# A three-stage attention and mixture-of-experts kernel: both borders of the expert stage rearranged

### What does this kernel compute?

```python
x = L0_attn_x                                     # [16, 256, 128], float32
x = layernorm(x + L0_attn(x))                     # 16 heads of 8; q and k RMS-normed per head; softmax; Wproj, bproj
x = layernorm(x + L0_ffn(x))                      # top-1 mixture of 16 experts
x = layernorm(x + L1_attn(x))                     # causal, 16 heads, keys of 8, values of 64
x = layernorm(x + L1_ffn(x))                      # 3 cycles: out += coupling * twist(out)

def L0_ffn(x):
    tokens = x.reshape(-1, 128)                   # 4096 tokens
    capacity = 320
    gate_logits = tokens @ gate_w.T
    top1 = argmax(gate_logits)
    mask = one_hot(top1)
    ranks = cumsum(mask, axis=0) - 1              # place of a token in its expert's queue
    mask = mask * (ranks < capacity)
    dispatch = tokens moved to [expert, rank]
    h = gelu(einsum('ecd,edf->ecf', dispatch, w1))        # d 128, f 512
    expert_out = einsum('ecf,efd->ecd', h, w2)
    return softmax(gate_logits)[top1] * expert_out[top1, rank]   # 0 where over capacity
```

### What was edited?

Around the experts, it does the following.

- First layer: TensorE does the ranks of the last batch but one ahead of its last context matmuls. The running slot counts are not updated after the last batch; the last slot indices are computed ahead of the fetch indices, and GpSimd's scatter waits for them alone.
- First layer's drain: 11, 4, 17 and 60 filler matmuls stand between and behind TensorE's last pieces of work.
- Expert loads: SyncE loads only the full tiles of expert 0 ahead of the border and ScalarE its short tile; expert 1 is loaded in the experts' block.
- Last expert: the short tiles go to another bank, so the full tiles are copied and stored ahead of them; the last short store is issued by ScalarE. The waits for all stores move from SyncE, ahead of the border, to GpSimd, ahead of the first gather. The first two batches of the first layer's result are loaded in the experts' block. The filler behind the experts is 12 matmuls instead of 30.
- Second layer: the first two value matmuls of batch 0 stand behind the first queries and keys and among those of batch 1, the second in another bank; the fillers are 66 and 12 instead of 60 and 10.

```diff
...
         gate_step, exp_sb, rank_ps, rank_step = (sem(n) for n in ("gate_step", "exp_sb", "rank_ps", "rank_step"))
+        last_fetch = sem("last_fetch")
         fold_ps, fold_sb, table_in = sem("fold_ps"), sem("fold_sb"), sem("table_in")
...
                 sp.wait_ge(sent[i], 16 * NB * B // 2)
-            for e in two:
-                for dram, sbuf in expert_tiles(disp_d, e, k["xe"][e]):
-                    sp.dma_start(sbuf, dram).then_inc(k["xe_in"][e], 16)
+            tiles = list(expert_tiles(disp_d, 0, k["xe"][0]))
+            for dram, sbuf in tiles[:1]:
+                sp.dma_start(sbuf, dram).then_inc(k["xe_in"][0], 16)
             for i in two:
...
                 last.then_inc(v_ps, 1)
+            def ranks(b):
+                pe.wait_ge(gate_step, b * GATE)
+                at = lambda n: ps_b[:, NB * VG + n * E:NB * VG + (n + 1) * E]
+                pe.matmul(at(0), k["tri_bf"][:, :], hot_bf[:, 0, :], start=True, stop=True)
+                pe.matmul(at(1), k["ones_bf"][:, :], hot_bf[:, 0, :], start=True, stop=False)
+                pe.matmul(at(1), k["tri_bf"][:, :], hot_bf[:, 1, :], start=False, stop=True)
+                pe.matmul(at(2), k["ones_bf"][:, :], hot_bf[:, 0, :], start=True, stop=False)
+                pe.matmul(at(2), k["ones_bf"][:, :], hot_bf[:, 1, :], start=False, stop=True)\
+                  .then_inc(rank_ps, 1)
 
...
                         last.then_inc(oT_ps, 1)
+                        if b == B:
+                            keep_awake(pe, k, ps_s[0], 11)
                     if c == CHUNKS - 1 and real(b + 1) and b != -1:
...
                         last.then_inc(attT_ps, 1)
+                        if b == B:
+                            keep_awake(pe, k, ps_s[0], 4)
                     if c == CONTEXT_AT + 3 and real(b - 1):
...
                         last.then_inc(proj_ps, 1)
+                        if b == B:
+                            keep_awake(pe, k, ps_s[0], 17)
                     if c == CHUNKS - 1 and real(b + 1):
...
                         values(b + 1)
+                    if c == CHUNKS - 1 and b == B - 1:
+                        ranks(b)
                     if c == CHUNKS - 1 and real(b):
                         context(b, p, CHUNKS - 1)
-                    if c == CHUNKS - 1 and real(b - 1):
...
+                    if c == CHUNKS - 1 and real(b - 1) and b != B - 1:
+                        ranks(b)
+                    if c == CHUNKS - 1 and b == B:
+                        keep_awake(pe, k, ps_s[0], 60)
 
...
             act.activation(below, below, ACT.Exp).then_inc(exp_sb, 1)
+            for i in two:
+                act.wait_ge(sent[i], 16 * NB * B // 2)
+            for dram, sbuf in list(expert_tiles(disp_d, 0, k["xe"][0]))[1:]:
+                act.dma_start(sbuf, dram).then_inc(k["xe_in"][0], 16)
 
...
                 s.wait()
+                if b == B - 1:
+                    return
                 s.did(dve.tensor_tensor(before[:, :], ps_b[:, NB * VG + 2 * E:NB * VG + 3 * E], before[:, :], ALU.add))
...
                 s.did(dve.scalar_tensor_tensor(moved[:, :], above[:, cols], kept_below, apart[:, :], ALU.is_lt, ALU.mult))
-                s.did(dve.scalar_tensor_tensor(k["fetch"][:, cols], above[:, cols], kept_below, picked[:, :], ALU.is_lt, ALU.mult))
+                if b < B - 1:
+                    s.did(dve.scalar_tensor_tensor(k["fetch"][:, cols], above[:, cols], kept_below, picked[:, :], ALU.is_lt, ALU.mult))
                 s.wait()
...
                 s.did(dve.tensor_tensor(sidx[p][:, :], moved[:, :], dump[:, cols], ALU.add))
-                s.end()
+                if b < B - 1:
+                    s.end()
+                else:
+                    dve.scalar_tensor_tensor(k["fetch"][:, cols], above[:, cols], kept_below, picked[:, :], ALU.is_lt, ALU.mult)\
+                       .then_inc(last_fetch, 1)
 
...
                     pool.wait_ge(ln_step, b * LN)
-                    pool.wait_ge(rank_step, b * RANK)
+                    pool.wait_ge(rank_step, b * RANK if b < B else B * RANK - 2)
                     for j in range(NB):
...
 
-def experts(nc, k, a, disp_d, eout_d):
+def experts(nc, k, a, disp_d, eout_d, x1_d):
 
...
         hT += [later[:, i * FC * CAP:(i + 1) * FC * CAP].rearrange("p (f n) -> p f n", n=CAP) for i in two]
-        ye = [sb(f"ye{i}", [P, FULL, C], FP32) for i in two]
-        y_rest = sb("y_rest", [P, C], FP32)
+        ye, y_rest, ye_out, rest_out = k["ye"], k["y_rest"], k["ye_out"], k["rest_out"]
         ps_x = pb("ps_x", [P, 512], FP32)
...
         ps_y = [pb(f"ps_y{i}", [P, 512], FP32) for i in two]
-        ye_out = [sem(f"ye_out{i}") for i in two]
-        rest_out = sem("rest_out")
         cleared, later_in, rows_set = (sem(n) for n in ("cleared", "later_in", "rows_set"))
...
 
+        def last_one(e):
+            return isinstance(e, int) and e == E - 1
+        def short_tiles(e):
+            return ps_x[:, 0:C] if last_one(e) else ps_y[1][:, FULL * C:(FULL + 1) * C]
         def rows(dram, e, first, n):
...
                     sp.dma_start(w1_sb[q][:, :], expert(w1, e + W)).then_inc(w1_in[q], 16)
-                if real(e + 4) and (not isinstance(e, int) or e + 4 >= 2):
+                if real(e + 4) and (not isinstance(e, int) or e + 4 >= 1):
                     wait_apart(sp, k, (xeT_ps, e + 3))
...
                 if real(e):
-                    wait_apart(sp, k, (y_sb, copies(he, q)))
                     full = rows(eout_d, e, 0, FULL * P).rearrange("(t p) c -> p t c", p=P)
+                    if last_one(e):
+                        sp.wait_ge(y_sb, copies(he, q) - 1)
+                    else:
+                        wait_apart(sp, k, (y_sb, copies(he, q)))
                     sp.dma_start(full, ye[p][:, :, :]).then_inc(ye_out[p], 16)
+                    if last_one(e):
+                        for b in two:
+                            sp.dma_start(k["xa"][b][:, :, :], x1_d[b * N:(b + 1) * N, :].rearrange("(j p) c -> p j c", p=P))\
+                              .then_inc(k["xa_in"][b], 16)
+                        sp.wait_ge(y_sb, copies(he, q))
                     if p == 1:
                         sp.dma_start(rows(eout_d, e - 1, FULL * P, REST), y_rest[0:REST, :]).then_inc(rest_out, 16)
-                        sp.dma_start(rows(eout_d, e, FULL * P, REST), y_rest[REST:P, :]).then_inc(rest_out, 16)
+                        if not last_one(e):
+                            sp.dma_start(rows(eout_d, e, FULL * P, REST), y_rest[REST:P, :]).then_inc(rest_out, 16)
                 if real(e) and real(e + W) and p == 1:
...
             pipelined(sp, step, 4, 0, E, W)
-            for i in two:
-                sp.wait_ge(ye_out[i], 16 * E // 2)
-            sp.wait_ge(rest_out, 32 * E // 2)
 
...
                     if p == 1:
+                        if last_one(e):
+                            last.then_inc(y_ps, 1)
                         for f in range(FC):
                             for d, half in ((1, slice(0, REST)), (0, slice(REST, P))):
-                                last = pe.matmul(ps_y[1][half, FULL * C:(FULL + 1) * C], hT[q - d][:, f, FULL * P:CAP],
+                                last = pe.matmul(short_tiles(e)[half, :], hT[q - d][:, f, FULL * P:CAP],
                                                  w2_sb[q - d][:, f, :], start=f == 0, stop=f == FC - 1)
...
             pipelined(pe, step, 2, 0, E, W, first=2)
-            keep_awake(pe, k, ps_h[0][:, 0, :], 30)
+            keep_awake(pe, k, ps_h[0][:, 0, :], 12)
 
...
             pipelined(act, step, 2, 0, E, W, first=1)
+            act.wait_ge(y_sb, copies(E // W - 1, W - 1))
+            act.dma_start(rows(eout_d, E - 1, FULL * P, REST), y_rest[REST:P, :]).then_inc(rest_out, 16)
 
...
                         at_least(dve, rest_out, 32 * half(0))
-                        dve.tensor_copy(y_rest[:, :], ps_y[1][:, FULL * C:(FULL + 1) * C]).then_inc(y_sb, 1)
+                        if last_one(e):
+                            dve.wait_ge(y_ps, E + 1)
+                        dve.tensor_copy(y_rest[:, :], short_tiles(e)).then_inc(y_sb, 1)
 
...
         eg = [sb(f"eg{i}", [P, NB, C], FP32) for i in two]
-        xa = [sb(f"xa{i}", [P, NB, C], FP32) for i in two]
+        xa, xa_in = k["xa"], k["xa_in"]
         y2 = sb("y2", [P, NB, C], FP32)
...
         w_turned = sem("w_turned")
-        fetched, xa_in = [sem(f"fetched{i}") for i in two], [sem(f"xa_in{i}") for i in two]
+        fetched = [sem(f"fetched{i}") for i in two]
         x2_step, pow2, pow3, x3_step = (sem(n) for n in ("x2_step", "pow2", "pow3", "x3_step"))
...
 
+        def values_bank(b, n):
+            return ps_d if b == 0 and n == 1 else ps_v
         def query_scores(b, c):
...
             def first_steps():
-                for b in range(3):
-                    load_x1(b)
+                load_x1(2)
                 load_queries(0)
...
```

(26 more changed lines are left out.)

### Where does the old version spend its time?

The page is one execution under the profiler, slowest core; times in us unless marked ns, Lnnn a source line. Parts: engine busy times, 40 slices in busy tenths (PEclk is TensorE's granted clock), DMA queues, the critical chain, the costliest instruction groups (busy, mean ns, idle before and its releaser), DMA issues.

```text
span 835.1 us, 19680 instructions
## 1 busy us (share of the span) xinstructions
PE 762.3 (91%) x7328; PEld 429.7 (51%) x7328; DVE 518.7 (62%) x1401; ACT 464.8 (56%) x737; POOL 312.9 (37%) x466
## 2 busy tenths in 40 slices
PE   3799999999569999799999999999999999999992
PEld 2344444443247777344655555555555555566440
DVE  6488888886511112547665787666776666636556
ACT  3698988898422221255444555444554445554675
POOL 5124334434371002344433544333453333224505
PEclk9999999999879999899999999999999999999997
DMA  5344454434155652325324554225552234222003
GB/s 184 89 117 123 131 134 124 121 99 106 32 137 154 169 143 57 95 52 109 80 45 95 108 109 102 65 59 102 109 109 68 63 76 97 59 58 57 1 1 101
DMA packets 111738, 78.06 MB, mean 93 GB/s; under 512 B 12528, under 2 KB 103088, under 8 KB 111648
## 3 DMA queue, kind: packets, MB, share of 16 engines
q1 hardware_dynamic: 106256, 70.38, 34.9%
q0 software_dynamic: 3664, 5.70, 2.8%
q10 hardware_dynamic: 1728, 0.79, 0.4%
HBM read 37.86 MB, written 13.63 MB: 62 GB/s over the span
## 4 chain that ended last, share of the span: by engine, by line
PE 36%; SPq 10%; DVE 6%; DMA 3%; issue 3%; POOL 2%; ACT 1%; ACTq 0%; DVEq 0%; POOLq 0%
PE l_ps_v L1415 7%; PE l_ps_c L1388 7%; SPq L113 4%; SPq L115 4%; PE l_ps_v L1316 4%; PE l_ps_d L1401 3%; PE l_by_query L1337 2%; DMA q_ring<-l_max_rows 2%; DVE l_rden L1970 2%; PE l_by_query L1328 2%; PE l_by_key L1370 1%; DVE l_neg_max L1958 1%; PE l_by_key L1511 1%; PE l_ps_m L1511 1%; DMA rden_d<-l_rden 1%
## 5 line engine op out<-in xcount | busy, mean ns | idle before, releaser
L1958 DVE TENSOR_REDUCE l_neg_max<-l_by_query 128x6 bf16<-128x768 f32 x125 | 119.6, 957 | 123.2 <-PE l_by_query L1341 121.3
L2238 POOL TENSOR_SCALAR_AFFINE_SELECT l_probs<-l_probs 128x512 f32<-128x512 f32 x128 | 88.0, 687 | 197.6 <-ACT l_probs L1664 197.3
L541 ACT ACTIVATE l_probs<-l_ps_s,minus_bound 128x1024 f32<-128x1024 f32 x128 | 137.7, 1122 | 9.0 <-PE l_ps_s L398 7.8
L1664 ACT ACTIVATE l_probs<-l_by_key 128x768 f32<-128x768 f32 x128 | 103.7, 810 | 66.2 <-PE l_by_key L1373 61.9
L1388 PE MATMUL l_ps_c<-l_probs,l_values 128*64 128x256 f32 (+1 forms) x1024 | 112.4, 341 | 0.0
L1388 PEld LDWEIGHTS l_ps_c<-l_probs,l_values 128*64 128x64 f32 x1024 | 62.5, 137 | 39.2 <-issue 20.2
L413 PE MATMUL l_ps_o<-l_probs,l_vpad 128*32 128x256 f32 x1024 | 82.0, 393 | 0.4 <-ACT l_probs L541 0.4
L1685 ACT ACTIVATE l_values<-l_ps_v 128x512 f32<-128x512 f32 x64 | 38.2, 597 | 66.6 <-PE l_ps_v L1316 64.1
L1316 PE MATMUL l_ps_v<-w_v,l_xT 128*128 128x512 f32 x128 | 72.0, 645 | 0.1
L1415 PE MATMUL l_ps_v<-w_o,l_ctx 128*128 128x128 f32 x512 | 65.8, 282 | 0.0
L2246 POOL DMA_INDIRECT l_eg<-eout_d,fetch x32 | 35.4, 1107 | 76.4 <-POOLq L943 68.8
(11 more groups left out here) (292 smaller groups left out, 1407.1 us busy)
## 6 DMA issues: line engine op xcount, KB each, us to landing
l_rrep<-rden_d SPq DMA_DIRECT2D x32, 512.0 KB
q_ring<-l_parts SPq DMA_DIRECT2D x192, 64.0 KB
k_ring<-l_parts SPq DMA_DIRECT2D x180, 64.0 KB
w_both<-in_L_ffn_w_dram SPq DMA_DIRECT2D x32, 256.0 KB, 3.3
disp_d<-zeros SPq DMA_DIRECT2D x8, 320.0 KB, 4.1
l_xin<-in_L_attn_x_dram SPq DMA_DIRECT2D x16, 128.0 KB, 2.5
l_xr<-in_L_attn_x_dram SPq DMA_DIRECT2D x16, 128.0 KB, 2.6
x_d<-l_x SPq DMA_DIRECT2D x16, 128.0 KB, 2.7
```

Of the source, the lines that this page charges most:

```text
L541: act.activation(probs[c % RING][:, :], ps_s[c % 2][:, :], ACT.Exp, bias=k["minus_bound"][:, :], scale=SCALE).then_inc(probs_sb, 1)
L1664: act.activation(probs[c % P_RING][:, :, 0:N + P], by_key[:, :, 0:N + P], ACT.Exp, scale=SCALE).then_inc(p_sb, 1)
L1958: dve.tensor_reduce(neg_max[:, :, half, :, h].rearrange("p a u -> p u a"), query_scores(b, c)[:, :, 0:3 * P].rearrange("p u (a q) -> p u a ...
L2238: pool.affine_select(out=corners, in_=corners, compare_op=ALU.is_ge, fill=0.0, base=0, pattern=[[0, 4], [1, P]], channel_multiplier=-1).th ...
```

### How fast was the old version?

| | before |
|---|---|
| median time, 3 runs | 831.2 us |
| profiled execution, its own time | 836.81 us |
| span of the profiled execution | 835.1 us |
| mean granted TensorE clock | 0.977 |
| TensorE busy | 762.3 us (91%) |
| VectorE busy | 518.7 us (62%) |
| ScalarE busy | 464.8 us (56%) |
| GpSimd busy | 312.9 us (37%) |

### What happened to the run time?

The edit hardly moved the run time (-0.47%).

| | before | changed |
|---|---|---|
| median time | 831.5 us (12 executions, 828.14 to 834.75) | 828.85 us (12 executions, 823.95 to 832.35) |
| ratio, 95% interval | | 0.9953, 0.9935 to 0.9972 |
| profiled execution, its own time | 836.81 us | 826.88 us |
| span of the profiled execution | 835.1 us | 825.2 us |
| mean granted TensorE clock | 0.977 | 0.986 |

The medians differ by 2.65 us and the means by 3.65; the ratio stands for 3.9 us less (0.47% of 831.5). So the gain is clear in the first set and not told apart from nothing in the second.

The account below looks back on a forecast made before the run. Single-step chains across two block boundaries were taken to set the time there, TensorE mostly waiting. Drain 3.9, gather 1.7 and values 1.1 summed to 6.7 us, taken as 6.2 after losses: 825.0 us, between 821.0 and 829.5.

Parts of the forecast that it names:

- Earlier last ranks: First layer's drain: ranks put ahead of the last context matmuls free DVE sooner for the last batch's divide, about 0.6 us.
- fewer steps and warm rank matmuls: First layer's drain: dropped steps of the last ranks and routes, and warm rank matmuls, give about 0.3 us.
- Fewer load issues ahead of the border: First border: fewer load issues ahead of the barrier, split over two queues, start TensorE about 0.5 us earlier.
- The fillers hold the clock into the experts: Drain into experts: 92 idle-time fillers hold the clock, 2.1 us on hidden matmuls plus 0.4 on transposes.
- The second border: Behind the experts: earlier last-store issue and moved barrier start the first gather sooner; 1.7 us carry to the first scores.
- an earlier issue of the last store: Behind the experts: an earlier short-tile copy and the second queue move the last store's issue by about 0.9 us.
- The barrier's 0.8: Ahead of the first gather: the barrier comes before the stores' landing, not behind it, about 0.8 us off.
- The first values in idle time: Second layer's start: first two values go into TensorE's idle time, saving 1.1 us ahead of the fifth scores.
- The rival: Fillers delay attention transposes, clock falls anyway, fillers hold up experts, thinner first scores lower it: 834 us; chance of slower 0.05.

### Why the prediction came out near the time but missed in its steps

The prediction was 825.0 us, 6.2 us less, between 821.0 and 829.5, with a chance of 0.70 for faster. The measured median was 828.85 us, 2.65 below that of the kernel before; the ratio 0.9953 stands for 3.9 us less. A second set of twelve executions of the same kernel gave 830.36 us, the ratio 0.9986 (1.2 us less, with an interval that includes no change). The direction was right in the first set; the size was too large, and that the median came to lie inside the range was in part luck. The sum ran: first border 3.9 us (shorter chain 0.9, loads 0.5, fillers 2.5), second border 2.8 us (earlier gather 1.7, values 1.1), and 0.5 off for losses.

**The main cause.** The change shortens chains of single steps by 1.3 to 1.7 us net, and what the time does beyond that goes with TensorE's clock, which the change doesn't hold. The steps, in the two traces of the changed kernel: the last token scatter starts 0.8 us sooner behind the last attention copy (9.79 to 8.97; the second trace of before had 10.03), it takes 0.4 to 0.5 us less from the issue of the token loads to the experts' first transposes (2.85 to 2.32 and 2.42), and 0.8 to 0.9 us less from the last output matmul to the first gather (4.84 to 3.94 and 4.00). That is 2.1 to 2.3 us. Of it 0.55 and 0.84 us go back in the landing of the last scatter.

The clock: the time that it was at 0.50 from the experts' first transposes to the second layer's ninth exponential, beside the stretch from the last attention copy to that exponential, in us:

| trace | at half clock | stretch |
|---|---|---|
| before | 16.1 | 156.7 |
| before, second trace | 15.0 | 156.2 |
| changed | 6.8 | 152.2 |
| changed, the two loads behind the last short store | 10.2 | 152.3 |
| changed, 74 fillers in place of 60 | 13.7 | 153.7 |
| changed, the first values in their old place | 20.5 | 157.1 |
| changed, second trace | 20.5 | 157.3 |
| changed, without the fillers | 20.6 | 157.4 |

A straight line between the changed kernels' rows of 13.7 and 20.5 us gives about 154.7 us at 15.6, an estimate, and that is 1.7 us below before: about what the chains give. The two traces of the changed kernel itself are those of 152.2 and 157.3 us: 5.2 us between two executions of one kernel, of which 0.3 us is the scatter's landing. Of its 24 timed executions the 14 with a mean granted clock of 0.982 or more took 827.4 us on the mean, the 10 others 831.3 (correlation of time and clock -0.82; within the two sets -0.62 and -0.93). Where in a timed execution the clock fell isn't known, and what sets it isn't shown.

**Earlier last ranks, 0.6 us, and fewer steps and warm rank matmuls, 0.3.** The first was right: the divide of the last batch moved from 2.10 to 1.34 us behind the copy, and the projection from 3.88 to 3.20. The second gave 0.14 us: fewer steps on VectorE, while the rank matmuls took 0.30 us in the kernel before, at half clock, and 0.28 at full. With the fillers taken out of the changed kernel the scatter came at 9.68 again, since the clock fell in the drain and the projection took 1.33 us in place of 0.76: a part of this gain is the fillers'.

**Fewer load issues ahead of the border, 0.5 us.** Right in size. But the fillers cost as much ahead of it. A packet of 16 KB of instructions, 0.96 to 1.40 us long, stood on the DMA engines while the last scatter landed, in all seven traces with fillers and in none of the four without; the token load was issued 1.66 to 2.18 us behind the scatter's end with it and 1.33 or 1.34 without. The prediction counted the fillers as free because TensorE was idle. They are 184 instructions (a weight load and a matmul each), and with them the next packet of instructions falls at this place. The Trainium skill, "Runtime: NRT & Kernel Launch", Instruction fetch mechanics, says that each engine's instructions are refilled in blocks of 16 KiB over a DMA queue of the sequencer's own; the packet's size here agrees. That the packet causes the delay is shown by its presence and absence only; moving it alone wasn't tried.

**The fillers hold the clock into the experts, 2.5 us.** This is the step that failed. They hold it while they run; then TensorE was idle for 2.0 to 2.9 us before the experts' first transposes, and in five of six traces with 60 fillers at the end the clock fell within 2 us of the experts' start, for 3.4 or 6.8 us. The first eight hidden matmuls took 3.99 to 4.61 us in those, 2.39 in the sixth. In the kernel before, the half clock covered 17 us, but 11 to 12 of them lay in the nearly idle drain: only 5 to 6 us fell on work. A fall that starts with the experts is 6.8 us on work, so moving it later gave nothing. With the fillers alone the kernel before got slower (ratio 1.0042, 3.5 us); its trace shows 1.5 us of that (157.98 against 156.4 us), and what the rest is stays open. With 74 fillers in place of 60 the idle time shrank to 0.9 us and the matmuls took 2.39 us, in one trace; as one trace with 60 did so too, this fits the gap as the reason and doesn't show it. The time was 0.9981 of before all the same. In that trace the clock then fell under the second layer's first queries and keys (18.5 us from gather to first scores, 16.8 before), but it is the shortest of that kernel's twelve executions and can't explain the median. The Trainium skill, "TensorE: Matmul & The Clock Gate", Part 1, says that activity releases the throttle and that the count of slow matmuls varies from run to run of one kernel with the gate's phase. The two traces of the changed kernel agree: 2.39 and 4.61 us for the same eight matmuls.

**The second border, 1.7 us.** Half of it came, 0.8 to 0.9 us. The prediction gave 0.9 to an earlier issue of the last store and 0.8 to a barrier that is passed ahead of the landing. The issue came 0.76 us sooner behind the last output matmul (1.70 to 0.94); here it overlooked that the change lets SyncE issue two loads (1.00 us) ahead of its last short store, which it issued 0.50 us behind ScalarE's. The barrier's 0.8 is the term that failed: from that issue to the gather it took 3.00 and 3.06 us in place of 3.14. The gather started 0.90 us behind the last landing in place of 1.25, but the store took 2.10 us to land in place of 1.89. With the two loads behind the last short store the stretch from the last output matmul to the gather shrank by another 0.5 us (3.94 to 3.42).

**The first values in idle time, 1.1 us.** Not seen, and the gather's gain was lost there too: from the first gather to the second copy of maxima the changed kernel took 30.49 and 31.21 us, before 29.63 and 29.52. The term took the value matmul ahead of the fifth scores for work on the critical path. It wasn't: in the kernel before, the rows of maxima were still landing when TensorE had done the scores and the value matmul behind it, and the next scores waited for them; in the changed kernel they wait for them too. Two things took the rest. In all traces but the two of before, one multiply-add of 128x128 on VectorE took 1.61 to 2.04 us in place of 0.35, ending 0.16 us behind a subtraction on GpSimd; VectorE was then late with the second batch's queries and keys, and the changed kernel's first maxima start 17.68 and 17.76 us behind the gather (17.48 and 17.37 before), though the first scores start 0.4 to 0.5 us sooner. It did so with the fillers alone as well, where the second layer is that of before, so the moved matmuls aren't what brings it about; it may be a part of what that run leaves open. And the clock fell soon after: in the changed kernel's traces the third value matmul, which now stands in that place, ran at half clock and took 2.07 us.

**The rival** (the fillers delay the last attention transposes, the clock falls all the same and the fillers hold up the experts, 834 us) was right in its second part and wrong in the others: the transposes came on time, and the fillers ended 2 to 3 us ahead of the experts.

The largest error in the argument was to sum both borders as fixed amounts. The change at the first border alone measured 1.0020 (0.9994 to 1.0046), that at the second alone 0.9992 (0.9966 to 1.0018); neither gives anything that can be measured by itself, and the sum lies inside what the clock moves from one execution to the next.

### What carries over to other kernels?

Ask whether filler matmuls reach up to the work that they are to keep fast: here 60 of them left 2.0 to 2.9 us idle and in five of six traces the clock fell on the first real matmuls; 74 left 0.9 us, and in the one trace of them it held. Ask where a half-clock stretch lies before taking it away: over nearly idle time it cost 0.24 us at most here in the kernel before, and a kernel's mean granted clock may rise while its time does too. Before a matmul is moved off a chain, look at what the next wait there ends on: a DMA that lands later takes the gain away. Before a wait is removed, look at what stands ahead of the awaited transfer in its queue, and what lands right behind the work that is moved off.

### What did the runs show of the hardware that was not expected?

- A multiply-add of two tensors on VectorE (128x128 f32, 0.35 us) took 1.61 to 2.04 us in the nine traces where a subtraction of two tensors on GpSimd began 0.29 to 0.71 us behind its start, and ended 0.16 us behind that subtraction each time; in the two where it began 0.74 us behind, it took 0.35.
- Instructions are traffic: one packet of 16 KB on the instruction queue, 0.96 to 1.40 us long, goes with a scatter that lands 0.3 to 0.8 us late.
- The clock falls far from any border as well: in the rest of the second layer, between the ninth exponential and the last stretch of half clock that ends every trace, two traces had two and three such stretches of 3.4 or 6.8 us and took 466.5 and 467.2 us from that exponential to the end, the three with one of 3.4 us took 461.9 to 464.4, and the six with none 459.7 to 461.8. In the 8 us ahead of these falls TensorE was never idle for more than 2.2 us at a time.
- A mean clock isn't comparable between kernels: the fillers alone raised it to 0.980 on the mean of the timed executions (before: 0.974) and the time rose by 0.4%.
- An unchanged body of 170 us took 178.4 us in one execution; of eleven traces ten lie between 170.1 and 170.9.
